# Weighing the values in attention: tail keys in tiles of 64 rows by 32 columns, all sums before all values

**Profile.** How to read it: one execution, slowest core, us unless ns; L and a number is a source line. 1 busy time by engine, 2 the same in 40 slices (tenths; PEclk the granted TensorE clock), 3 DMA queues, 4 the chain that set the end, 5 groups by cost and what they waited for, 6 DMA issues and landing times. The chain is left out here.

```text
span 1019.8 us, 18723 instructions
## 1 busy us (share of the span) xinstructions
PE 873.7 (86%) x6606; PEld 732.7 (72%) x6607; DVE 355.5 (35%) x1022; ACT 366.4 (36%) x748; POOL 196.7 (19%) x270
## 2 busy tenths in 40 slices
PE   6689999973999999999999645997898699999970
PEld 3366777643999999999999333765575489999960
DVE  5366677423312111211211427676655100000003
ACT  2467777631221212212112142675574422121210
POOL 3121142222000000000000623233341000000015
PEclk9589999975999999999999755898998989999995
DMA  8400010106566566566554212201110354745414
GB/s 299 168 1 2 2 37 27 43 26 227 204 242 221 204 226 235 205 222 233 214 207 195 78 56 82 101 21 43 42 38 7 155 209 164 238 165 199 163 61 123
DMA packets 33757, 137.24 MB, mean 135 GB/s; under 512 B 5952, under 2 KB 17344, under 8 KB 24096
## 3 DMA queue, kind: packets, MB, share of 16 engines
q1 hardware_dynamic: 26064, 115.57, 31.8%
q0 software_dynamic: 7632, 20.85, 6.0%
HBM read 117.52 MB, written 18.87 MB: 134 GB/s over the span
## 5 line engine op out<-in xcount | busy, mean ns | idle before, releaser
L912 PE MATMUL bank<-xtT,arena 128*128 128x128 f32 x2496 | 292.5, 277 | 0.0
L912 PEld LDWEIGHTS bank<-xtT,arena 128*128 128x128 f32 x2496 | 287.5, 194 | 0.1
L921 PE MATMUL bank<-arena,hidT 128*128 (+1 forms) x848 | 193.7, 379 | 1.4 <-DVE xy L1540 1.4
L921 PEld LDWEIGHTS bank<-arena,hidT 128*128 128x128 f32 x848 | 156.3, 190 | 20.8 <-issue 2.2
L569 POOL DMA_DIRECT2D ffn<-xy x63 | 34.2, 542 | 510.0 <-DVE xy L1540 510.0
L703 PE MATMUL bank<-fast 96*128 96x308 f32 x256 | 95.4, 388 | 33.9 <-DVE nmax L1338 32.7
L1338 DVE TENSOR_REDUCE nmax<-bank 128x2 f32<-128x308 f32 x224 | 102.5, 471 | 62.2 <-PE bank L703 61.0
L1540 DVE COPY xy<-bank 128x256 f32<-128x256 f32 x63 | 26.8, 425 | 234.5 <-PE bank L921 234.5
L1020 ACT ACTIVATE arena<-bank 128x512 f32<-128x512 f32 x160 | 90.4, 598 | 11.9 <-PE bank L735 6.7
L703 PEld LDWEIGHTS bank<-fast 96*128 96x128 f32 x256 | 51.7, 207 | 57.7 <-DVE nmax L1338 38.9
L597 PE MATMUL bank<-ident,arena 128*96 128x128 f32 (+2 forms) x384 | 74.4, 309 | 16.4 <-ACT fast L1004 5.3
(11 more groups left out here) (177 smaller groups left out, 956.0 us busy)
## 6 DMA issues: line engine op xcount, KB each, us to landing
arena<-in_w SPq DMA_DIRECT2D x40, 1408.0 KB, 6.1
arena<-in_u SPq DMA_DIRECT2D x31, 1024.0 KB, 4.9
xy<-rows SPq DMA_DIRECT2D x63, 128.0 KB, 5.0
ffn<-xy POOLq DMA_DIRECT2D x63, 128.0 KB, 3.7
arena<-in_w SPq DMA_DIRECT2D x9, 768.0 KB, 9.6
rows<-xtT SPq DMA_DIRECT2D x17, 128.0 KB, 4.8
pack<-in_pack SPq DMA_DIRECT2D x2, 1024.0 KB, 7.1
X<-in_x SPq DMA_DIRECT2D x1, 1792.0 KB, 7.8
```

The lines of the kernel that those rows point to most:

```text
L912: m = t.matmul(dst, w[:, k, n * P:(n + 1) * P], xtT[:, u, k, :], start=k == 0, stop=k == KC - 1)
L921: m = t.matmul(mY[:, 0:D], hidT[:, u, c * P:(c + 1) * P], arena[:, bass.ds(e * SW[L] + c * D, D)], start=c == 0, stop=c == nk - 1)
```

**Old kernel.**

| what | value |
|---|---|
| median of 3 runs | 1018.77 us (1018.15 to 1019.6) |
| the profiled execution's own time | 1021.45 us |
| its span | 1019.8 us |
| TensorE matmuls, busy | 873.7 us (86%) |
| TensorE weight loads, busy | 732.7 us (72%) |
| ScalarE, busy | 366.4 us (36%) |
| VectorE, busy | 355.5 us (35%) |
| granted TensorE clock, mean | 0.904 |

**Task.**

```python
def _L0_xattn_ref(x, context, Wq, bq, Wk, bk, Wv, bv, Wo, bo):
    ...
    scores = jnp.einsum('bhtd,bhcd->bhtc', q, k) / jnp.sqrt(jnp.asarray(d, x.dtype))
    attn = jax.nn.softmax(scores, axis=-1)
    out = jnp.einsum('bhtc,bhcd->bhtd', attn, v)
    out = out.transpose(0, 2, 1, 3).reshape(B, T, D)
    return out @ Wo.T + bo
...
x = x + _L0_xattn_ref(_layernorm(x), ctx_1024, ...)
x = x + _L0_ffn_ref(_layernorm(x), ...)
x = x + _L1_xattn_ref(_layernorm(x), ctx_1024, ctx_1024, ...)
x = x + _L1_ffn_ref(_layernorm(x), ...)
```

**Modification.**

`weigh` is called twice a unit as before, now once for the sums (`half` 0) and once for the values (`half` 1), each for both banks. The tail keys' matmuls come first in a call and contract 64 partitions instead of 128: partitions 0 to 63 for bank 0, 64 to 127 for bank 1. The matmuls of the first 128 keys are as before. Both increments of `pv_mm`, one a bank, are in the second call; the wait for the banks' readers is one wait at the first call.

```diff
--- before.py
+++ after.py
@@ -742,26 +742,30 @@
                             i = t.matmul(dst, identr, maskM if m < NS else maskT, start=False, stop=True)
                     i.then_inc(s["st_mm"], 1)
 
-                def weigh(u, a):
+                def weigh(u, half):
+
 
 
                     U, b = NU * L + u, u // UB
-                    if a == 0:
+                    if half == 0:
                         pe.wait_ge(s["exped"], ME * (U + 1))
                         pe.wait_ge(s["v_cp"], 4 * (L * NB + b + 1))
-                    if U > 0:
-                        pe.wait_ge(s["oT_in"], 2 * U - 1 + a)
-                    for half in range(2):
-                        for k in range(HP + 1):
+                        if U > 0:
+                            pe.wait_ge(s["oT_in"], 2 * U)
+                    cols = (slice(UN, 2 * UN), slice(0, UN))[half]
+                    for a in range(2):
+                        at = slice(2 * a * TC, 2 * (a + 1) * TC)
+                        for g in range(4):
+                            t.matmul(bO[a][g * TC:(g + 1) * TC, cols], (ont[at, a], vt[at, b, 4 * a + g])[half],
+                                     probs[at, NS + g // 2, g % 2 * UN:(g % 2 + 1) * UN], start=True, stop=False)
+                    for a in range(2):
+                        for k in range(HP):
                             for g in range(4):
                                 j = 4 * a + g
-                                if k < HP:
-                                    w, rows = (vX[:, b, j, k], onm[:, k])[half], probs[:, j, k * UN:(k + 1) * UN]
-                                else:
-                                    w, rows = (vt[:, b, j], ont[:, a])[half], probs[:, NS + g // 2, g % 2 * UN:(g % 2 + 1) * UN]
-                                m = t.matmul(bO[a][g * TC:(g + 1) * TC, half * UN:(half + 1) * UN], w, rows,
-                                             start=k == 0, stop=k == HP)
-                    m.then_inc(s["pv_mm"], 1)
+                                m = t.matmul(bO[a][g * TC:(g + 1) * TC, cols], (onm[:, k], vX[:, b, j, k])[half],
+                                             probs[:, j, k * UN:(k + 1) * UN], start=False, stop=k == HP - 1)
+                        if half == 1:
+                            m.then_inc(s["pv_mm"], 1)
 
                 def output(u, x):
                     U, T = NU * L + u, NT * L + UT * u + x
```

**Predicted.** TensorE was taken as the limit in the first attention (155.5 of 170 us busy). Delays add 13.3 us, last units give back up to 0.9, net about 12, plus a little for incomplete overlap: 1032 us, range 1021 to 1048.

**Outcome.** Slower: a run takes 3.0% more time than it did.

The kernel got slower: 1049.16 us, the median of 4 runs (1043.82 to 1053.87), against 1019.11 us before (1018.15 to 1019.6). The ratio is 1.0295, with a 95% interval of 1.0243 to 1.0346. The profiled execution took 1043.82 us, with a span of 1042.2 us.

What follows compares the result with a forecast made beforehand.

Steps and rivals of the forecast that it cites:

- the saving of a call: TensorE's weighing calls: tails side by side, 16 half-matmuls in 0.46 us instead of 0.91; 0.9 us a unit, 14.6 over 16.
- the delay of a turn: Work behind bank 0's late completion: 1.0 us later per first-attention unit, 0.9 per second, 7 units each, 13.3 us more.
- The way to the other side: Later slack of the unit absorbs the delay and TensorE's saving stands whole: 1004 us; chance of faster 0.09.

**Why the prediction was wrong.**

**The direction and the mechanism held.** The prediction said that the late completion of bank 0 (the values and sums of the first eight heads, both complete only in the second call) delays the logarithm of its sums, with the copy of the maxima behind it on ScalarE, and that this costs more than the tiles of 64 rows save. This is the main cause of the 30 us, shown from two sides. With every matmul and tile kept, but bank 0's values moved into the first call, the kernel took 1023.8 us instead of 1049.2. With the late completion kept, but the maxima's copy and the queries' copy put ahead of the logarithm and a maximum and the queries' bias ahead of the product, it took 1011.2 us, 0.6% less than the kernel before. The new order without the small tiles took 1057.7 us, so the tiles don't make the loss.

**The size did not.** The prediction was 1032 us, 13 us more than before; measured were 30 us more, 1.2 us outside the range. The steps that failed are two terms of the sum, the saving of a call and the delay of a turn, and the clock, which was put at nothing.

- *The saving of a call.* "If they run side by side, 16 half-matmuls of a call take 0.46 us instead of 0.91." They took 0.59 instead of 0.89, so a call saves 0.27 to 0.30 us and not 0.45. The loads of all 16 take 0.18 us, and then the loads pause for 0.41 us until the first one in a tile of 128 rows. The Trainium skill, "TensorEngine Tiling (Array Packing)", Tiling Modes, says that tiles work in parallel and that changing the tiling mode drains TensorE; the 0.18 and the 0.41 us agree with both. With nothing that the turn needs behind the late completion, the tiles were worth 7.1 us (1018.3 against 1011.2), not 14.6.
- *The delay of a turn.* It was put at 1.0 us in the first attention and 0.9 in the second. Turns at full clock grew by 1.54 us in the first, and all seven turns of the second by 1.64 us in the mean (155.74 us together against 144.29). In a turn of the first attention the transposes came 8.67 us behind the first weighing, 8.28 by the prediction; most of that difference is the smaller saving of two calls. The first exponential slipped by 1.61 us, 0.2 us more than the transposes: "All of TensorE's later work and the exponentials move with them" took one chain for all, and VectorE has its own. It waited 3.24 us for its product, and a maximum and the queries' bias stood behind that. With the copy alone put ahead of the logarithm the stall before the transposes went, but TensorE then waited 0.48 us for the bias, and the exponential was still 0.74 us later than before (10.50 against 9.76). In a turn of the second attention TensorE waited for the bias (0.93 us) and not for the copy, and moving the copy gained only 0.2 us over its first five turns.
- *The clock, which was not in the sum.* The stall leaves TensorE idle for 1.78 us (2.12 in the seventh turn), and behind it the granted clock fell to 0.50, the lower of its two levels, for about 7 us, in the sixth turn of the first attention and again in the seventh. They took 20.2 and 19.3 us. With the copy ahead of the logarithm there was no such stall, the clock stayed at 1.00, and the same turns took 15.5 and 14.3 us. Of these 9.7 us TensorE was busy for 6.35 (17.38 + 15.60 us against 14.36 + 12.27) and idle for the rest: about 6 us are an estimate of what the clock took there. Which turns are hit differs. In a second profile of the same kernel the third turn, with the same stall of 1.78 us, took 24.4 us at 0.86 where it had taken 22.4 at 1.00. The Trainium skill, "TensorE: Matmul & The Clock Gate", Part 1, says that idleness puts the clock at 1.2 GHz and activity brings it back to 2.4 GHz; the two levels and the fall behind the stall agree.

What the clock took of the whole 30 us stays open, as no run changed it by itself. Between the two profiled executions it can't be much: both have a mean of 0.904 over the whole execution. The other executions of the changed kernel took up to 1053.9 us, that one at 0.892. Taken again on another chip, it took 1052.7 us at 0.893 to 0.895, and the kernel before there 1017.1 us at 0.903 to 0.912. In the mean these are 222 us at half the clock (0.106 of 1051 us, doubled) against 187 (0.092 of 1017, doubled). The 35 us more are worth at most 18 of the 36 us between the two, as an estimate, and less where TensorE was idle anyway.

**The way to the other side** was that later slack would absorb the delay, with 1004 us. The turns show no such slack: each of the first attention's grew. It came about only once the queues were put in another order, with 1011.2 us.

**What to carry to other kernels.**

Whoever regroups work so that two results become complete together should look at who consumes the first one, and at what stands behind that consumer in the order of its engine: here the wait, with the low clock that it brought, cost about 38 us (1049.2 against 1011.2, on two chips 1.6 us apart), and the work saved was worth 7. Look at the queue of every consuming engine and not of one alone: with one step moved on ScalarE the kernel took 1027.3 us, and TensorE waited for VectorE next; with steps moved on both it took 1011.2. And a stall of TensorE of 1.8 us in a stretch that runs at full clock can cost more than its length, by the low clock behind it: the same turn with the same stall took 24.4 us with such a fall and 22.4 without.

**What the runs showed of the hardware.**

At some changes of the tile's shape the weight loads pause. The pause was 0.41 us from the tails of 64 x 32 to the matmuls of 128 x 32 in the kernel after, and as long from those to the scores' 96 x 128 (142.92 us, "0.41 <-issue"). Ahead of the first call's tails, coming from the scores, it was 0.15 us (140.47 us). Tiles of 64 x 32, eight of them over two banks, took the weights of 16 half-matmuls in 0.18 us, 11 ns each, where the loads of 32 in tiles of 128 x 32 took 1.45 us, 45 ns each. And a stall of TensorE of 1.78 us was enough for the granted clock to fall to 0.50 in the sixth turn of the first profile, while stalls of the same 1.78 us in its second to fifth turns left it at 1.00; in the second profile of the same kernel it fell behind the stalls of the third and the fourth too.
